# Graph, mixing and expert layer: both inverse roots of a block made together on VectorE, gelu and queries in alternating order on ScalarE

## The edit

Each iteration has one chain of twelve operations on VectorE (`both_roots`) that makes the inverse roots of both norms side by side, in two columns: a first guess from the bits of the variance, then three Newton steps, each waiting for the operation before. The square roots on ScalarE are gone. Gelu and the queries' relu and exp stand in half-steps 5 and 7, in an order that swaps with each block. The second norm's application moves to 6, the first's to 8, and the transposes, the output, the attention and the next x each move on by a half-step.

```diff
@@ -51,6 +51,7 @@
 ROW = C + 3
 NOWHERE = 1 << 17
 EPS = 1e-5
+SEED = float(0x5f3759df)
 EPS_ATTN = 1e-6
 FT = F // P
 RB = [0, 14, 28, 42, NBLK]
@@ -807,11 +808,8 @@
         qT, att = (kf[:, i, :].rearrange("p (a c) -> p a c", c=P) for i in range(2))
         den = work.take("den", [P, CH, P // DH])
         st1, st2 = work.take("st1", [P, 6]), work.take("st2", [P, 6])
-        mv1, mv2 = work.take("mv1", [P, 2]), work.take("mv2", [P, 2])
-        sd1, sd2 = work.take("sd1", [P, 1]), work.take("sd2", [P, 1])
-        r1, r2 = work.take("r1", [P, 1]), work.take("r2", [P, 1])
-        nm1, nm2 = work.take("nm1", [P, 1]), work.take("nm2", [P, 1])
-        tmp1, tmp2 = work.take("tmp1", [P, 1]), work.take("tmp2", [P, 1])
+        mv = work.take("mv12", [P, 2, 2])
+        ve, tmp12, r12, nm12 = (work.take(n, [P, 2]) for n in ("ve12", "tmp12", "r12", "nm12"))
         x1n = work.take("x1n", [P, C])
         x1T = work.take("x1T", [P, CH, P])
         gT = work.take("gT", [P, CH, P])
@@ -889,7 +887,8 @@
         p_kv = p_q[:].rearrange("p a c -> p (a c)")
         p_kk = [p_nd[:].rearrange("p a c -> p (a c)"), p_y[:]]
         KSTEP = PER // KVB
-        X_AT, Q_AT, Y_AT, A_AT = 0, 4, 8, 10
+        X_AT, Q_AT, Y_AT, A_AT = 0, 4, 9, 11
+        NEWTON = 2 + 3 * 3 + 1
         MIX_STEPS = MIX_PERIODS * SPV
         MOVE_AT, SEL_AT, START_AT, COMBINE_AT, ADD_AT, X2_AT, TURN_AT, COPY_AT, CODE_AT = 0, 2, 4, 5, 7, 8, 9, 11, 13
         DENSE_AT = 2
@@ -909,10 +908,10 @@
         kx_ok, kxT_ok, kr_ok, kv_act, k_ok, kvz_st = (sem("k_" + n, st) for n in ("xn", "xnT", "kr", "act", "k", "z"))
         xn_ok, xnT_ok, q_rel, q_exp, qT_ok, den_ok = (sem("m_" + n, st) for n in (
             "xn", "xnT", "qrel", "qexp", "qT", "den"))
-        t_mul, t_add, s_st1, var1, std1, n1 = (sem("m_" + n, st) for n in (
-            "tmul", "tadd", "st1", "var1", "std1", "n1"))
+        t_mul, t_add, s_st1, var1, roots = (sem("m_" + n, st) for n in (
+            "tmul", "tadd", "st1", "var1", "roots"))
         x1n_ok, x1T_ok, gelu_ok = (sem("m_" + n, st) for n in ("x1n", "x1T", "gelu"))
-        s_st2, var2, std2, n2, yn_ok, fin = (sem("m_" + n, st) for n in ("st2", "var2", "std2", "n2", "yn", "fin"))
+        s_st2, var2, yn_ok, fin = (sem("m_" + n, st) for n in ("st2", "var2", "yn", "fin"))
         (lg_ok, mean_ps, centred, x2_ok, var_ok, std, cols_ok, turned, xT_ok, l_ps, dv, bn_ok, e_ok, e_act,
          oh_ok, cum, one_lo_ok, one_hi_ok, low_node, high_node, mapped, scaled, slots_ok) = (sem("r_" + n, st) for n in (
             "lg", "mean", "centred", "x2", "var", "std", "cols", "turned", "xT", "lps", "dv", "bn", "e",
@@ -1455,18 +1454,13 @@
                 s.wait_ge(kr_ok, b + 1)
                 nc.scalar.activation(ke[:, u, :], kr[:], ACT.Exp, scale=-1.0).then_inc(kv_act, 1)
 
-            def std_t(c):
-
-                s.wait_ge(var1, c + 1)
-                nc.scalar.activation(sd1[:], mv1[:, 1:2], ACT.Sqrt, bias=g["eps_ln"][:]).then_inc(std1, 1)
-
             def normalised_t(c):
 
-                s.wait_ge(n1, c * 5 + 5)
+                s.wait_ge(roots, c * NEWTON + NEWTON)
                 if c > 0:
                     s.wait_ge(built, x1_turned(c - 1))
-                nc.scalar.activation(x1n[:], att[:].rearrange("p a c -> p (a c)"), ACT.Identity, scale=r1[:],
-                                     bias=nm1[:]).then_inc(x1n_ok, 1)
+                nc.scalar.activation(x1n[:], att[:].rearrange("p a c -> p (a c)"), ACT.Identity, scale=r12[:, 0:1],
+                                     bias=nm12[:, 0:1]).then_inc(x1n_ok, 1)
 
             def x1_transposed(c):
                 s.wait_ge(built, x1_turned(c))
@@ -1481,15 +1475,10 @@
                     nc.scalar.activation(gT[:, a, :], p_t[:, a, :], ACT.Gelu, bias=g["cols"]["b1"][:, a:a + 1]
                                          ).then_inc(gelu_ok, 1)
 
-            def std_y(c):
-
-                s.wait_ge(var2, c + 1)
-                nc.scalar.activation(sd2[:], mv2[:, 1:2], ACT.Sqrt, bias=g["eps_ln"][:]).then_inc(std2, 1)
-
             def normalised_y(c):
 
-                s.wait_ge(n2, c * 5 + 5)
-                nc.scalar.activation(yn[:], p_y[:, 0:C], ACT.Identity, scale=r2[:], bias=nm2[:]
+                s.wait_ge(roots, (c + 2) * NEWTON + NEWTON)
+                nc.scalar.activation(yn[:], p_y[:, 0:C], ACT.Identity, scale=r12[:, 1:2], bias=nm12[:, 1:2]
                                      ).then_inc(yn_ok, 1)
 
             def x_normalised(b):
@@ -1530,22 +1519,17 @@
                 b = it - first_mix
                 if k == 1 and b < NBLK:
                     x_transposed(b)
-                if k == 2 and 0 <= b - 3 < NBLK:
-                    std_y(b - 3)
-                if k == 4 and 0 <= b - 1 < NBLK:
-                    std_t(b - 1)
-                if k == 5:
-                    if 0 <= b - 3 < NBLK:
-                        normalised_y(b - 3)
-                    if 0 <= b - 2 < NBLK:
-                        gelu(b - 2)
-                    if b < NBLK:
-                        queries(b)
-                if k == 7 and 0 <= b - 1 < NBLK:
+                if k == 5 + 2 * (b % 2) and 0 <= b - 2 < NBLK:
+                    gelu(b - 2)
+                if k == 7 - 2 * (b % 2) and b < NBLK:
+                    queries(b)
+                if k == 6 and 0 <= b - 3 < NBLK:
+                    normalised_y(b - 3)
+                if k == 8 and 0 <= b - 1 < NBLK:
                     normalised_t(b - 1)
-                if k == 9 and 0 <= b - 1 < NBLK:
+                if k == 10 and 0 <= b - 1 < NBLK:
                     x1_transposed(b - 1)
-                if k == 10 and b + 1 < NBLK:
+                if k == 11 and b + 1 < NBLK:
                     x_normalised(b + 1)
 
             def fill(n):
@@ -1853,35 +1837,48 @@
                     t2 = att[:].rearrange("p a c -> p (a c)")
                     nc.vector.tensor_tensor(t2, t2, xn[:, b % 2, :], ALU.add).then_inc(t_add, 1)
 
-            def norm(b, n, src, ready, made, stt, st_sem, mv, var, sd, std, r, nm, tmp, s_n):
-
-                V = nc.vector
+            def norm1(b, n):
+
                 if n == 0:
-                    v.wait_ge(ready, made)
-                    V.bn_stats(stt[:], src).then_inc(st_sem, 1)
+                    v.wait_ge(t_add, b + 1)
+                    V.bn_stats(st1[:], att[:].rearrange("p a c -> p (a c)")).then_inc(s_st1, 1)
                 if n == 1:
-                    v.wait_ge(st_sem, b + 1)
-                    V.bn_aggr(mv[:], stt[:]).then_inc(var, 1)
-                if n == 2:
-                    v.wait_ge(std, b + 1)
-                    V.reciprocal(r[:], sd[:]).then_inc(s_n, 1)
-                if n > 2:
-                    v.wait_ge(s_n, b * 5 + n - 2)
-                if n == 3:
-                    V.scalar_tensor_tensor(tmp[:], mv[:, 1:2], EPS, r[:], ALU.add, ALU.mult).then_inc(s_n, 1)
-                if n == 4:
-                    V.scalar_tensor_tensor(tmp[:], tmp[:], -0.5, r[:], ALU.mult, ALU.mult).then_inc(s_n, 1)
-                if n == 5:
-                    V.scalar_tensor_tensor(r[:], tmp[:], 1.5, r[:], ALU.add, ALU.mult).then_inc(s_n, 1)
-                if n == 6:
-                    V.scalar_tensor_tensor(nm[:], mv[:, 0:1], -1.0, r[:], ALU.mult, ALU.mult).then_inc(s_n, 1)
-
-            def norm1(b, n):
-                norm(b, n, att[:].rearrange("p a c -> p (a c)"), t_add, b + 1, st1, s_st1, mv1, var1, sd1, std1, r1, nm1,
-                     tmp1, n1)
+                    v.wait_ge(s_st1, b + 1)
+                    V.bn_aggr(mv[:, 0, :], st1[:]).then_inc(var1, 1)
 
             def norm2(b, n):
-                norm(b, n, p_y[:, 0:C], built, output_made(b), st2, s_st2, mv2, var2, sd2, std2, r2, nm2, tmp2, n2)
+
+                if n == 0:
+                    v.wait_ge(built, output_made(b))
+                    V.bn_stats(st2[:], p_y[:, 0:C]).then_inc(s_st2, 1)
+                if n == 1:
+                    v.wait_ge(s_st2, b + 1)
+                    V.bn_aggr(mv[:, 1, :], st2[:]).then_inc(var2, 1)
+
+            def both_roots(it, i):
+
+                c = it - first_mix - 1
+                lo, hi = (0 if c < NBLK else 1), (2 if c >= 2 else 1)
+                var, r, t, w = mv[:, lo:hi, 1], r12[:, lo:hi], tmp12[:, lo:hi], ve[:, lo:hi]
+                if i == 0:
+                    v.wait_ge(var1, min(c + 1, NBLK))
+                    wait(v, var2, c - 1)
+                else:
+                    v.wait_ge(roots, c * NEWTON + i)
+                if i == 0:
+                    V.tensor_scalar(w, var, EPS, None, ALU.add).then_inc(roots, 1)
+                elif i == 1:
+                    V.tensor_scalar(r.bitcast(I32), w.bitcast(I32), -0.5, SEED, ALU.mult, ALU.add
+                                    ).then_inc(roots, 1)
+                elif i == NEWTON - 1:
+                    V.scalar_tensor_tensor(nm12[:, lo:hi], mv[:, lo:hi, 0], -1.0, r, ALU.mult, ALU.mult
```

(19 more changed lines are left out.)

## The computation

```python
def _layernorm(x, axis=-1, eps=1e-05):
    m = jnp.mean(x, axis=axis, keepdims=True)
    v = jnp.var(x, axis=axis, keepdims=True)
    return (x - m) / jnp.sqrt(v + eps)

# mixing: linear attention over all 6250 nodes, 8 heads of 32
    def _L0_mix_ref(x, Wqkv, ln1_g, ln1_b, W1, b1, W2, b2, ln2_g, ln2_b):
...
        q = jax.nn.elu(q) + 1.0
        k = jax.nn.elu(k) + 1.0
        kv = jnp.einsum('nshd,nshm->nhmd', k, v)
        ksum = jnp.sum(k, axis=1)
        z = 1.0 / (jnp.einsum('nlhd,nhd->nlh', q, ksum) + EPS_ATTN)
        t = jnp.einsum('nlhd,nhmd,nlh->nlhm', q, kv, z)
        t = t.reshape(n, f, c)
        x1 = layer_norm(t + x, ln1_g, ln1_b)
        h = jax.nn.gelu(jnp.einsum('nfc,oc->nfo', x1, W1) + b1, approximate=False)
        y = jnp.einsum('nfc,oc->nfo', h, W2) + b2
        return layer_norm(y + x1, ln2_g, ln2_b)
...
# graph part: messages of 200000 edges summed by destination, then relu;
# expert part: top-1 routing of nodes to 8 experts with a capacity
    edge_index = jnp.stack([src, dst])
    xn = _layernorm(x, axis=-1)
    x = x + _L0_gnn_ref(edge_index, xn, L0_gnn_W, L0_gnn_b) + _L0_mix_ref(xn[None], L0_mix_Wqkv, ...)[0]
    x = x + _L0_ffn_ref(_layernorm(x, axis=-1)[None], L0_ffn_gate_w, L0_ffn_gate_b, ...)[0]
    return x
```

## The kernel as it stood

| what | value |
|---|---|
| median of three executions | 2630.99 us (2625.14 to 2633.06) |
| the profiled execution's own time, and its span | 2627.53 us, 2625.8 us |
| busy over the span: TensorE, VectorE, ScalarE, GpSimd | 2275.9, 1712.3, 1362.2, 281.8 us |
| TensorE, VectorE, ScalarE busy in 600 to 1100 us | 435.33, 324.23, 291.11 us of 500, granted clock 0.90 |
| the same in 1100 to 1600 us | 432.01, 341.46, 294.48 us of 500, granted clock 0.92 |
| ScalarE's table loads, 600 to 1700 us | 45 + 44 + 44 at 1283 ns |
| ScalarE's small square roots, 600 to 1700 us | 44 + 44 at 295 ns |
| ScalarE's relu and exp of the queries, 600 to 1700 us | 44 each, at 383 and 416 ns |

### Profiler output for the unedited kernel

How to read it: one execution, slowest core, us unless ns; L and a number is a source line. 1 busy time by engine, 2 the same in 40 slices (tenths; PEclk the granted TensorE clock), 3 DMA queues, 4 the chain that set the end, 5 groups by cost and what they waited for, 6 DMA issues and landing times.

```text
span 2625.8 us, 41576 instructions
## 1 busy us (share of the span) xinstructions
PE 2275.9 (87%) x14083; PEld 1625.5 (62%) x14083; DVE 1712.3 (65%) x5505; ACT 1362.2 (52%) x2927; POOL 281.8 (11%) x297
## 2 busy tenths in 40 slices
PE   2749999988898888888888888899998986999998
PEld 2635555666565565565555656666665654899897
DVE  3664444666666666666666766676766665688786
ACT  0345444555655555555555656554444443555563
POOL 7110000000000000000000000000000000243442
PEclk7879999998898988899899989899998988999999
DMA  5000000000000000000000000000111002332230
GB/s 169 9 7 3 3 3 3 3 3 3 3 5 3 3 3 3 3 3 3 3 3 5 3 3 3 3 5 27 37 35 29 33 19 78 97 87 89 63 92 14
DMA packets 51711, 63.21 MB, mean 24 GB/s; under 512 B 15648, under 2 KB 43900, under 8 KB 51378
## 3 DMA queue, kind: packets, MB, share of 16 engines
q1 hardware_dynamic: 26674, 28.66, 3.4%
q0 software_dynamic: 10336, 21.41, 3.0%
q10 hardware_dynamic: 14496, 10.53, 1.2%
HBM read 42.43 MB, written 20.92 MB: 24 GB/s over the span
## 4 chain that ended last, share of the span: by engine, by line
PE 66%; ACT 10%; DVE 9%; issue 6%; DMA 1%; ACTq 1%; POOL 0%; DVEq 0%; another core or an unknown queue 0%; POOLq 0%; SPq 0%
PE p_m L1149 24%; PE p_b L1139 12%; PE p_q L1231 3%; PE p_y L1406 3%; PE p_s L1406 3%; PE p_b L1392 3%; PE p_y L1213 3%; ACT L1481 2%; PE p_s L1160 2%; DVE one_edge L1766 2%; PE p_y L1218 2%; ACT adj L1554 1%; PE p_m L1392 1%; DVE one_src L1766 1%; PE p_nd L1392 1%
## 5 line engine op out<-in xcount | busy, mean ns | idle before, releaser
L1149 PE MATMUL p_m<-node_halves,adj 128*128 128x512 f16 x3626 | 1007.3, 396 | 12.5 <-DVE rows_v L1793 10.9
L1554 ACT CAST adj<-p_b 128x392 f16<-128x392 f32 x1184 | 563.1, 485 | 868.5 <-PE p_b L1139 857.4
L1766 DVE TENSOR_TENSOR one_src<-iota,codes 128x512 bf16<-128x512 bf16 x1184 | 499.0, 421 | 649.5 <-PE p_b L1139 638.8
L1139 PE MATMUL p_b<-one_edge,one_src 128*128 128x98 bf16 x4736 | 613.0, 267 | 164.3 <-ACT adj L1554 155.8
L1139 PEld LDWEIGHTS p_b<-one_edge,one_src 128*128 128x128 bf16 x4736 | 459.5, 117 | 418.7 <-issue 200.6
L1149 PEld LDWEIGHTS p_m<-node_halves,adj 128*128 128x128 f16 x3626 | 363.8, 106 | 249.2 <-issue 54.9
L1766 DVE TENSOR_TENSOR one_edge<-iota,codes 128x392 bf16<-128x392 bf16 x1184 | 421.0, 356 | 0.0
L1087 POOL DMA_INDIRECT src_e<-in_srcR,item_chunk x37 | 37.8, 1021 | 1830.6 <-DVEq L1788 1830.4
L1116 POOL DMA_INDIRECT out_dram<-oo,slot_node x64 | 74.6, 1165 | 220.9 <-DVE oo L2169 202.3
L1231 PE MATMUL p_q<-wq_sb,xnT_m 128*128 128x512 f32 x196 | 97.1, 620 | 0.3 <-ACT xnT_m L1441 0.3
L1098 POOL DMA_INDIRECT rows<-node_features,slot_row x64 | 73.2, 1144 | 165.6 <-DVE slot_node L2276 146.6
(11 more groups left out here) (345 smaller groups left out, 3697.1 us busy)
## 6 DMA issues: line engine op xcount, KB each, us to landing
w1raw<-in_w SPq DMA_DIRECT2D x8, 1024.0 KB, 5.4
w2raw<-in_w SPq DMA_DIRECT2D x8, 1024.0 KB
res<-in_x SPq DMA_DIRECT2D x7, 896.0 KB, 7.1
node_features<-res ACTq DMA_DIRECT2D x20, 256.0 KB
out_dram<-res ACTq DMA_DIRECT2D x20, 256.0 KB
out_dram<-res SPq DMA_DIRECT2D x1, 1152.0 KB
fb_b<-in_fb SPq DMA_DIRECT2D x1, 1024.0 KB, 9.3
rows<-node_features,slot_row POOLq DMA_INDIRECT x64, 4.1
```

The lines of the kernel that those rows point to most:

```text
L1139: mm = pe.matmul(p_b[n % 2][:, u * HI2:(u + 1) * HI2], one_src[:, n % ONER, :, u], one_edge[:, n % ONER, :, u], start=True, stop=True)
L1149: mm = pe.matmul(p_m[:], adj[:, k % 2, h, :], node16[:, h, :], start=(h == 0), stop=(h == NBLK - 1))
L1554: nc.scalar.copy(adj[:, n // SPV % 2, :, n % SPV * 2 * IB:(n % SPV + 1) * 2 * IB] .rearrange("p h (u r) -> p h u r", r=2), p_b[n % 2][:, 0 ...
L1766: V.tensor_tensor(tile[:, n % ONER], iota4[:, 0:m, :], codes[:, q % 2, a, at:at + IB].rearrange("p (m u) -> p m u", m=1) .broadcast_to([P, ...
```

## On the chip

The edit saved 5.7% of the run time.

The changed kernel takes 2477.57 us (median of four, 2475.87 to 2483.6) against 2628.06 us before: ratio 0.943, 95% interval 0.9406 to 0.9455, 150 us less. The forecast was 2518 us, range 2470 to 2565.

A forecast was written before the change was run, and what follows sets the result against it. The prediction took TensorE in the mixing stage to be held up by ScalarE: 138 us of waits and up to 37 us of clock, some 175 us, less 60 handed back, gives 115 us gained, so 2518 us, range 2470 to 2565.

The forecast's parts named there:

- What bounds the stage: Mixing stage: TensorE waits for ScalarE's copies out of two p_b buffers, 2.8 us a block, 138 us over 49 blocks.
- The clock: Mixing stage: after a wait the granted clock drops to 0.62 for 4 us, costing up to 1.5 us, 37 us in all.
- What is handed back: Mixing stage: VectorE's twelve operations beside the one-hots and ScalarE's closer steps return about 1.2 us a block, 60 us in all.
- The path of the gain: ScalarE in mixing: 2.57 us of table loads go per block; the one left stands with relu and exp, gelu elsewhere.
- The other side: VectorE's dense chain makes TensorE wait 3.0 us a block, the clock falls as before, about 2641 us; chance of slower 0.03.

## Review

### Why the prediction was right on the time and on what held TensorE up, and wrong on what it takes to free it

The main cause, outright: ScalarE must copy each of TensorE's edge products out of two p_b buffers, and before the change it did 4.4 us of other work (two table loads, gelu, relu, exp and the second norm's application) between two of these copies. TensorE ran out of buffers, 57 times in the 49 blocks, and then lost granted clock too. The change cut that piece of work short, from usually 4.80 us between two copies' starts to 2.40 us. Moving the work to half-steps of its own is enough for that: the kernel before with nothing else changed than these half-steps, so with all its square roots and all three table loads a block, took 2448.51 us, ratio 0.9283 (0.9268 to 0.9299); the full change took 2477.57 us, ratio 0.943 (0.9406 to 0.9455).

- **What bounds the stage: right.** The forecast said that TensorE is held up by ScalarE's copies, 138 us over the stage, and that waits of under 1 us are left. The mixing stretch shows 129.1 us of that wait before, 8.9 us less than forecast, and 11.3 us after, in 23 waits of half a microsecond on average (the longest 1.4).
- **The clock: right in kind, too small.** It put up to 37 us on the clock that falls after each wait. TensorE's busy time for the same 6300 matmuls fell by 58.5 us, from 1017.33 to 958.87, while the granted clock rose from 0.92 to 0.98 of 2.4 GHz. The matmuls that come right behind the wait show it most: those of the hidden layer's output averaged 552 ns before and 424 ns after.
- **What is handed back: too large.** It took 60 us off for the dense chain on VectorE and for ScalarE's closer steps. Idle time fell by 91.5 us, so of the 129.1 us only 37.6 came back: TensorE's waits for ScalarE that remain sum to 32.3 us (gelu 16.3, copies 11.3 and 2.0, x1n 1.2, xn_m 1.5), and its waits for VectorE grew only from 19.7 to 25.5 us. Three terms were mis-sized: 21.5 us too little for the clock, 22.4 us too much handed back, and 8.9 us too much wait to begin with. The first two less the third are the 35 us between the 115 us of gain forecast and the 150 measured. (115 us off 2630.99 us is 2516 us; the forecast said 2518.)
- **The path of the gain: this step failed.** The prediction counted two loads a block, 2.57 us, as what goes, and spoke of the half-steps only as where the remaining load stands. With the swap undone, so that there were two loads a block in half-steps apart, the kernel took 2458.37 us (0.9366, 0.9347 to 0.9385), less than with one. With the square root back on ScalarE and three loads a block, apart, it took 2486.22 us (0.9468). With two loads in one half-step it took 2568.37 us. So a load that stands apart costs next to nothing, and 98 loads fewer were not the source of 150 us: the kernel that keeps them all, moved apart, is the faster one. That the forecast range held although this step failed is in part luck: the change also moved the work apart, and either way of shortening the piece gives nearly the whole gain.
- **Swap and half-steps stand in for each other.** With gelu and queries in one half-step and swapped (one load in the piece, usually 3.05 us from copy to copy) the kernel took 2467.35 us, with the fixed order in that half-step 2568.37 us. (The latter is still 55 us less than the 2623.8 us that the kernel before took beside it; whether the roots' removal or the second norm's new place gave this was not run apart.) When three copies of 1.00 us in all were put behind the swapped pair, it went back up to 2537.05 us (the usual piece 3.95 us), and TensorE's wait for the p_b copies from 27.2 to 68.4 us. Either remedy brings the piece to where the two buffers nearly cover it, and then the other has little left to give. The forecast had put that point at one step, about 1.25 us. No kernel here has pieces that short; waits are small at 2.4 us from copy to copy (11.3 to 17.4 us in the whole stretch) and at 3.05 us (27.2 us), and large at 3.95 us (68.4 us).
- **The swap has a price.** In every second block gelu comes in half-step 7, and the output's matmuls in 9 wait for it: 18 waits, 16.3 us in the stretch. With gelu always in 5 TensorE has no such wait, and the mixing stretch is 1005.1 us and not 1019.3. Why the kernel with only the half-steps moved is shorter still by 5 us of the stretch (1000.1) wasn't isolated; VectorE has 21 us less to do there (768.27 us busy against 789.01).
- **The other side**, that VectorE's chain of twelve operations makes TensorE wait as long as ScalarE did, did not come: its waits for the one-hots are 4.1 us. The chain did make ScalarE wait, 41.2 us for the second norm's numbers against 9.2 us before, but ScalarE still idled 429 us for TensorE's products in the same stretch, so most of that was probably its own slack. With the square root back on ScalarE that wait was 0.2 us and the mixing stretch no shorter (1026.9 us against 1019.3), though with more loads; no run takes the wait away alone.

A row of the Trainium skill's page "ScalarE: Activation LUTs", in the section "Rules for kernel authors", says to group functions by table set and do all of one before switching. The swap is that rule, and ScalarE's busy time did fall with it and with the roots' removal, from 684.39 to 542.26 us in the mixing stretch. In this case it paid while the work stood in one piece (2568.37 us without it, 2467.35 us with it); with the pieces apart, undoing it made the kernel faster (2477.57 to 2458.37 us).

### What to carry to other kernels

When one engine empties buffers for the busy engine, look for the longest time that it spends between two such emptyings, and compare it with what the buffers cover, before you count its work. Split that piece or shorten it; here either one gave nearly all that was to be had, and the cheaper one was moving a few calls. When a change bundles several remedies, try the one that only moves work alone: here it beat the bundle.

### What the runs showed of the hardware that was not expected

- A switch of ScalarE's table took 1.31 us from the end of one activation to the start of the next. In the kernel with only the half-steps moved, relu ends at 1219.28, the load runs from 1219.30 for 1.28 us, and exp starts at 1220.59; loads average 1283 ns. In the changed kernel, where no load stands between them, exp starts 0.03 us after relu's end (1205.76 to 1205.79). The Trainium skill ("ScalarE: Activation LUTs", section "What ACT_TABLE_LOAD costs") gives the same 1283 ns and adds about 1380 ns of drain, 2.66 us in all. The trace has no such second part at this switch, and the measurement decides.
- The clock is a large part of what TensorE's waits cost here (up to 4.5 us each): 58.5 of the 150 us came as faster matmuls. Across the kernels the granted clock goes with TensorE's idle time: 0.92 at 152.0 us idle, 0.94 at 119.8, 0.96 at 102.0, 0.98 to 0.99 at 49.6 to 64.2.
- Twelve dependent operations of 128x2 on VectorE, six in each of two half-steps, start 0.18 to 0.21 us apart within a half-step, and one took hardly longer than one of 128x1: 159 to 169 ns on average, against 143 to 160 ns before.
